# A fused four-layer transformer kernel on one NeuronCore: the ReLU feed-forward of chunks 1 to 3 is dealt out anew over the tanh attention stage

## The chip, the cores and the metric

The kernel runs on one core of a Trainium2 chip. The metric is the device time in microseconds, lower is better. TensorE (PE in the profile), VectorE (DVE), ScalarE (ACT), GpSimd (POOL) and the DMA queue of SyncE (SP) each execute their own list of instructions in order and meet only through semaphores.

## What is computed

Two sequences of 1024 positions and 256 features pass through four layers; each layer adds an attention over 77 context rows and then a feed-forward, both on the layer norm of x. The change touches the middle: the feed-forward of layer 1 and the attention of layer 2, with the feed-forward of layer 2 behind them.

```python
# L1 feed-forward: 256 -> 1024 -> 256
h = relu(ln(x) @ W1 + b1)
x = x + h @ W2 + b2
# L2 attention ("tangent" stage: additive attention through a tanh)
f = ln(x)
txt_proj = ctx @ Ws;  feat_proj = f @ W
h = tanh(txt_proj[:, None] + feat_proj[:, :, None] + b)   # every position x 77 rows x 256
rho = einsum('bftd,d->bft', h, w) + mask
att = softmax(rho);  txt_h = att @ ctx
x = x + tanh(txt_h @ Wcw + bcw) * f + tanh(txt_h @ Wcb + bcb)
# L2 feed-forward: 8 experts, weights by a routing function, silu(gate) * up
```

## The kernel before

The 2048 positions lie in four chunks of 512 (c = 0 to 3). `middle()` computes the three parts above as one stage. In it one list of steps, `order`, is written out once, and each engine walks the list and executes its own part of each step. Every step is put into the list with a number, its due time; the list is sorted by it. Due times are no times of the chip, they only set the order. A tanh step of chunk c has due time 40 c + k, k = 0 to 39, so the scale is "one tanh".

The steps, with the lines at which the profile shows them:

- `var`, `norm`, `turn`, `take`, `low` (kind 1, 2, 3: ahead of the ReLU layer, of the tanh, of the experts): the layer norm of a chunk. VectorE aggregates the statistics (L2164, L2166), GpSimd makes 1/sigma (L2077), VectorE normalises (L2174), TensorE transposes two halves (L1888), ScalarE copies each half out of the bank (L2006; L1998 for kind 2), VectorE takes the low part (L2180) and so frees the bank. All transposes, `feat`, `turn_rho` and `logits` share this one bank and one counter, so they come strictly in turn.
- `up1`, `relu1`, `down1` (m = 0 to 7): the ReLU layer in 8 pieces of 128 hidden units. `up1` is 6 matmuls of 512 columns on TensorE (each product is split into three, L281 to L283), `relu1` one operation on ScalarE (L2013), `down1` 4 matmuls of 256 columns (L1910, shown as 8 records). `h` is a ring of four. `add1` on VectorE (L2190) adds the sum to x behind the last down1 and takes new statistics (L2154).
- `feat`: two halves of feat_proj (L1920); VectorE copies each (`take_feat`, L2199).
- `pre`, `tanh`, `rho`: 40 groups of 3 or 4 context rows. For `pre` VectorE forms the sums (L2211); chunk 0 has 4 of 5 groups there, the others 2 of 5. `tanh` on ScalarE takes the sum (L2021), or makes it itself in 3 or 4 operations (L2028). `rho` on TensorE contracts them, 8 records for 4 rows (L1931). The ring of tanh results has four buffers: group k needs rho k - 4 done.
- `take_rho`, `turn_rho`, `soft`, `exp2`, `dots`, `gate`, `apply`: softmax, gates and the update of x for the chunk (VectorE L2216 to L2251, TensorE L1939, ScalarE L2033, L2038).
- `logits`, `up3`, `act3`, `mul3`, `down3`, `add3`, `route`, `hi3`, `lo3`: the experts, 16 pieces per chunk, from due time 49.6 on for chunk 0.

The lines that set the due times of the ReLU layer before:

```python
def F1(c):
    return (-60, -49, 2, 36)[c]
F1_STEP = (1, 1, 3.6, 1.2)
...
at = F1(c) + F1_STEP[c] * m
put(at, "up1", c, m)
put(at + 0.2, "relu1", c, m)
put(at + 2 * F1_STEP[c] + 0.1, "down1", c, m)
...
put(F1(c) + 10 * F1_STEP[c] + 0.3, "add1", c)
```

So chunks 0 and 1 go through the ReLU layer ahead of the first tanh (due time 0), chunk 2 is spread over the tanh of chunk 0, and chunk 3 lies around its end and in the first tanh of chunk 1.

Of the kernel before, what the change touches and what calls it, by code (L numbers as in the profile page):

```python
# [90 lines left out]
def build(nc, d, only=range(8)):  # L91
    ctx = ExitStack()
    with ctx:
# [1556 lines left out]
        def middle():  # L1650
# [83 lines left out]
            NG1, NG3 = 8, 16  # L1734
# [9 lines left out]
            def ahead_of_tanh(c, k):  # L1744
                return adder(c, k) != "scalar"
# [13 lines left out]
            def put(at, name, c, k=0):  # L1759
                order.append((at, len(order), name, c, k))  # L1760
# [5 lines left out]
            def put_normalise(kind, c, at, gap):  # L1766
                put(at, "var", c, kind)
                put(at + gap, "norm", c, kind)
                for kt in range(KT):
                    put(at + (2 + kt) * gap, "turn", c, (kind, kt))  # L1770
                    put(at + (2.1 + kt) * gap, "take", c, (kind, kt))
                    if kind != 2:
                        put(at + (2.5 + kt) * gap, "low", c, (kind, kt))

            def F1(c):
                return (-60, -49, 2, 36)[c]
            F1_STEP = (1, 1, 3.6, 1.2)

            def F3(c):
                return 40 * (c + 1) + 9.6  # L1780
            for c in range(NC):
                put_normalise(1, c, F1(c) - (6, 6, 3, 3)[c], 0.5)
                for m in range(NG1):
                    at = F1(c) + F1_STEP[c] * m
                    put(at, "up1", c, m)
                    put(at + 0.2, "relu1", c, m)
                    put(at + 2 * F1_STEP[c] + 0.1, "down1", c, m)
                put(F1(c) + 10 * F1_STEP[c] + 0.3, "add1", c)

                A = 40 * c  # L1790
                early = 49.6 if c == 0 else 9
                gap = 1.0 if c == 0 else 0.7
                put_normalise(2, c, A - early, gap)
                for e in range(KT):
                    put(A - early + (4 + e) * gap, "feat", c, e)
                    put(A - early + (4.3 + e) * gap, "take_feat", c, e)
                for k in range(NGR):
                    if ahead_of_tanh(c, k):
                        put(A + k - 1.5, "pre", c, k)
                    put(A + k, "tanh", c, k)  # L1800
                    put(A + (k | 1) + 1.2 + (0.9 if k < 2 else 0) + 0.01 * (k % 2), "rho", c, k)
                A += 40
                put(A + 1.0, "take_rho", c)
                put(A + 1.4, "turn_rho", c)
                put(A + 1.7, "soft", c)
                put(A + 2.4, "exp2", c)
                put(A + 2.9, "dots", c)
                put(A + 3.9, "gate", c)
                put(A + 4.2, "apply", c)
                put_normalise(3, c, A + 5.0, 1.1)  # L1810
                put(A + 9.2, "logits", c)
                put(A + 9.4, "tanh_logits", c)
                for m in range(NG3):
                    at = F3(c) + 2.5 * m
                    put(at, "up3", c, m)
                    put(at + 1.0, "act3", c, m)
                    put(at + 1.3, "mul3", c, m)
                    put(at + {NG3 - 2: 3.2, NG3 - 1: 1.6}.get(m, 5.1), "down3", c, m)
                    if m % 2:
                        put(at + 6.2, "add3", c, m // 2)  # L1820
                put(F3(c) + 0.5, "turn_logits", c)
                put(F3(c) + 0.8, "zone", c)
                put(F3(c) + 1.5, "exps3", c)
                for k in range(8):
                    put(F3(c) + 2.0 + k * 0.9, "route", c, k)
# [490 lines left out]
        def quantised(n):  # L2316
# [242 lines left out]
            def sp_store(eng):  # L2559
                for c in range(NC):  # L2560
# [7 lines left out]
                  lambda: feed_forward("f0_", 12, first_routed=4, experts=16, route=GroupRoute),  # L2568
                  lambda: attention(Attention("a1_", 1024, False, False, None, True)),
                  middle,  # L2570
                  lambda: attention(Attention("a3_", 256, True, False, -1e15, True)),
                  lambda: quantised("f3_")]
# [107 lines left out]
```

## Time and profile before

| | |
|---|---|
| median of 3 runs | 1603.37 us (1600.24 to 1605.0) |
| the profiled execution | 1602.08 us |
| its span | 1599.9 us |
| mean granted TensorE clock | 0.959 of full |
| busy: TensorE, VectorE, ScalarE, GpSimd | 1422.5, 1056.7, 846.4, 375.1 us |
| the middle stage in the trace | some 680 to 1335 us |

The rows below are from that profiled execution. A row of a timeline has the start, the duration of what is merged into it, the engine, line and operation, output and inputs, the count, and in brackets how long the engine had been idle and what released it. The ends of matmuls are modelled and overlap the next start; the distance between two starts says more than a duration. A row of the table by stretches has, for each engine, busy us in the stretch (and how many instructions), then the granted clock of TensorE.

### The profile page before, as it was taken

Reading aid. Unit: us, or ns where it says so; the run is one execution under the profiler, and the core shown is the slowest. Engines: PE = TensorE matmul, PEld = TensorE weight load, DVE = VectorE, ACT = ScalarE, POOL = GpSimd, SP = SyncE. Lnnn points to the kernel's source line nnn. Section 1 sums busy time; section 2 is a strip of 40 time slices with the busy share of each in tenths; the row PEclk is TensorE's granted clock in tenths of the full one; section 3 lists DMA queues with packets and bytes.
Section 4 is the critical chain, followed back from the end, with each engine's and each line's share of the span. In section 5 each row is a group of like instructions: output and inputs, shape, how many; then the busy total and the mean of one; then the engine's idle time right before and its main releaser. Section 6 shows DMA issues by size and latency. Waiting matters only on the chain. (4 is left out here: it accounts for less than half of the span.)

```text
span 1599.9 us, 23186 instructions
## 1 busy us (share of the span) xinstructions
PE 1422.5 (89%) x7864; PEld 1083.7 (68%) x7864; DVE 1056.7 (66%) x2384; ACT 846.4 (53%) x1562; POOL 375.1 (23%) x310
## 2 busy tenths in 40 slices
PE   6999968999998999787979899999999996899975
PEld 5777857888877898675336555565566785788842
DVE  4688866765675777623565766654765747799966
ACT  1566643222222665322987986785795111464575
POOL 1344444223222556310010000000000001366610
PEclk9999979999999999988999999999999999999988
DMA  8343120000000200130000000000000001000001
GB/s 259 125 116 79 32 106 1 1 1 0 0 0 1 78 0 0 65 126 0 1 0 1 1 1 1 1 1 1 1 1 1 1 1 57 1 1 1 1 1 52
DMA packets 33404, 44.62 MB, mean 28 GB/s; under 512 B 11779, under 2 KB 29317, under 8 KB 30758
## 3 DMA queue, kind: packets, MB, share of 16 engines
q1 hardware_dynamic: 33318, 43.51, 8.2%
q8 instruction: 50, 0.82, 0.2%
q14 instruction: 36, 0.29, 0.1%
HBM read 41.41 MB, written 2.10 MB: 27 GB/s over the span
## 5 line engine op out<-in xcount | busy, mean ns | idle before, releaser
L2028 ACT ACTIVATE a_ring<-a_fT,a_txt 128x512 f32<-128x512 f32 x306 | 194.2, 710 | 17.7 <-PE psum L1931 17.7
L1931 PE MATMUL psum<-a_ring,a_wide 128*32 128x512 f32 x1232 | 155.0, 606 | 8.9 <-ACT a_ring L2021 6.4
L2211 DVE TENSOR_SCALAR a_ring<-a_fT,a_txt 128x512 f32<-128x512 f32 x310 | 128.6, 481 | 50.4 <-PE psum L1931 50.2
L1115 POOL TENSOR_TENSOR a_pr<-a_pr,a_rs 128x1232 f32<-128x1232 f32 x48 | 108.1, 2252 | 207.3 <-DVE a_rs L851 207.3
L2021 ACT ACTIVATE a_ring<-a_ring 128x2048 f32<-128x2048 f32 (+1 forms) x80 | 146.5, 1849 | 18.4 <-DVE a_ring L2211 18.3
L2077 POOL TENSOR_TENSOR rstd<-ve,mhalf 128x4 f32<-128x4 f32 x12 | 12.7, 1057 | 548.4 <-DVE ve L2166 548.4
L1980 PE MATMUL psum<-f_wd,m_h 128*128 128x256 f32 x512 | 123.6, 385 | 7.2 <-DVE x L2291 7.1
L281 PE MATMUL psum<-a_A,a_lnT 128*128 (+2 forms) x288 | 113.7, 395 | 10.3 <-DVE a_lnT_lo L902 8.4
L1980 PEld LDWEIGHTS psum<-f_wd,m_h 128*128 128x128 f32 x512 | 97.4, 192 | 24.0 <-issue 8.4
L1003 ACT ACTIVATE a_pT<-psum 128x512 fp32r<-128x512 f32 (+1 forms) x144 | 65.1, 487 | 91.7 <-PE psum L756 91.3
L281 PE MATMUL psum<-a_VO,a_pT 128*128 128x256 f32 (+1 forms) x320 | 96.7, 302 | 15.6 <-DVE a_pT_lo L836 14.5
L1491 POOL TENSOR_TENSOR f_h_lo<-f_h,f_h_hi 128x512 fp32r<-128x512 f32 x48 | 63.8, 1330 | 166.4 <-ACT f_h_hi L1459 166.4
L282 PE MATMUL psum<-a_A_lo,a_lnT 128*128 (+2 forms) x288 | 102.2, 355 | 0.0
L283 PE MATMUL psum<-a_A,a_lnT_lo 128*128 (+2 forms) x288 | 102.0, 354 | 0.0
L1470 ACT ACTIVATE f_th<-psum 128x512 f32<-128x512 f32 x48 | 28.8, 600 | 133.3 <-PE psum L283 133.2
L1931 PEld LDWEIGHTS psum<-a_ring,a_wide 128*32 128x32 f32 x1232 | 33.6, 110 | 94.5 <-issue 61.8
L281 PE MATMUL psum<-m_lnT,f_wg_hi 128*128 128x512 f32 x192 | 89.7, 467 | 4.3 <-DVE m_lnT_lo L2180 4.2
L2291 DVE SCALAR_TENSOR_TENSOR x<-psum,f_cw,x 128x256 f32<-128x256 f32 x128 | 54.4, 478 | 56.0 <-PE psum L1980 55.9
L283 PE MATMUL psum<-a_VO,a_pT_lo 128*128 128x256 f32 (+1 forms) x320 | 91.4, 286 | 0.0
L282 PE MATMUL psum<-a_VO_lo,a_pT 128*128 128x256 f32 (+1 forms) x320 | 91.2, 285 | 0.0
L777 PE MATMUL psum<-a_VO,a_pT 128*128 (+3 forms) x320 | 77.5, 390 | 3.0 <-ACT a_pT L1003 3.0
L847 DVE TENSOR_REDUCE a_sm<-a_pr 128x16 f32<-128x1232 f32 (+1 forms) x48 | 61.1, 1274 | 28.7 <-ACT a_pr L1032 14.7
(329 smaller groups left out, 3711.5 us busy)
## 6 DMA issues: line engine op xcount, KB each, us to landing
a_fs<-in_fside SPq DMA_DIRECT2D x8, 1232.0 KB, 7.2
a_mk<-in_mask SPq DMA_DIRECT2D x4, 616.0 KB, 8.6
a_wk<-in_a_Wk SPq DMA_DIRECT2D x2, 1024.0 KB, 4.8
a_wv<-in_a_Wv SPq DMA_DIRECT2D x2, 1024.0 KB, 7.1
a_wqT<-in_a_WqT SPq DMA_DIRECT2D x2, 1024.0 KB, 9.1
a_wo<-in_a_Wo SPq DMA_DIRECT2D x2, 1024.0 KB, 10.8
x<-in_x SPq DMA_DIRECT2D x2, 1024.0 KB, 13.2
f_wg<-in_f_wg SPq DMA_DIRECT2D x1, 2048.0 KB, 8.5
```

The costliest lines, as they stand in the source:

```text
L281: eng.matmul(out, w_hi, v_hi, start=start, stop=False, skip_group_check=True)
L282: eng.matmul(out, w_hi, v_lo, start=False, stop=False, skip_group_check=True)
L283: return eng.matmul(out, w_lo, v_hi, start=False, stop=stop, skip_group_check=True)
L777: ins = eng.matmul(bank(5 + i, 0, D), pT[i][0:rows, r, :], v, start=r == 0, stop=r == NR - 1)
L1003: ins = eng.activation(pT[i][:, full[0]:full[-1] + 1, :].rearrange("p a n -> p (a n)"), psum[:, o:o + len(full) * P], ACT.Copy)
L1115: eng.tensor_tensor(v, v, rs[:, i, :].unsqueeze(2).broadcast_to([P, H, S2]), ALU.mult).then_inc(s["probs_done"], 1)
L1491: eng.tensor_tensor(h_lo[m % 4][:], h[m % 2][:], h_hi[m % 4][:].bitcast(F32), ALU.subtract).then_inc(lo_done, 1)
L1931: ins = eng.matmul(bank(RHO)[32 * q:32 * q + 32], wide[:, e, 31 - r:63 - r], ring[i % RING][:, q, :], start=k == 0, stop=r == last and e = ...
L1980: ins = eng.matmul(bank(O0 + q // 2, D * (q % 2), D), h[j % 4][:, P * q:P * q + P], d3[:, k, :], start=k % 2 == 0 and q % 2 == 0, stop=k % ...
L2021: eng.activation(to[:, 0:len(ts), :], to[:, 0:len(ts), :], ACT.Tanh).then_inc(tanh_done, 1)
L2028: ins = eng.activation(to[:, q, :], fT[c % 2][:, e, :], ACT.Tanh, bias=txt[:, e, col:col + 1])
L2211: ins = eng.tensor_scalar(ring[i % RING][:, q, :], fT[c % 2][:, e, :], txt[:, e, col:col + 1], None, ALU.add)
```

## The change

The due times of the ReLU layer alone are changed. Chunk 0 stays. Of chunk 1, up1 0 to 3 stay ahead of the tanh, and up1 4 to 7 go to 0.5, 2.5, 4.5 and 6.5, between the tanh of chunk 0. Chunks 2 and 3 start at 9 and 25 with steps of 1.9, one up1 and one down1 to about two tanh. Normalisation and `add1` of each chunk move along. No instruction is added or taken away.

```diff
-            def F1(c):
-                return (-60, -49, 2, 36)[c]
-            F1_STEP = (1, 1, 3.6, 1.2)
+            def up1_at(c, m):
+                if c == 0:
+                    return -60 + m
+                if c == 1:
+                    return -49 + m if m < 4 else 0.5 + 2 * (m - 4)
+                return (9, 25)[c - 2] + 1.9 * m
+
+            def down1_at(c, m):
+                if m + 2 < NG1:
+                    return up1_at(c, m + 2) + 0.1
+                return up1_at(c, NG1 - 1) + 0.1 + (m + 3 - NG1) * (1 if c == 0 else 1.9)
...
-                put_normalise(1, c, F1(c) - (6, 6, 3, 3)[c], 0.5)
+                put_normalise(1, c, up1_at(c, 0) - (6, 6, 3, 3)[c], 0.5)
                 for m in range(NG1):
-                    at = F1(c) + F1_STEP[c] * m
-                    put(at, "up1", c, m)
-                    put(at + 0.2, "relu1", c, m)
-                    put(at + 2 * F1_STEP[c] + 0.1, "down1", c, m)
-                put(F1(c) + 10 * F1_STEP[c] + 0.3, "add1", c)
+                    put(up1_at(c, m), "up1", c, m)
+                    put(up1_at(c, m) + 0.2, "relu1", c, m)
+                    put(down1_at(c, m), "down1", c, m)
+                put(down1_at(c, NG1 - 1) + 0.2, "add1", c)
```

The order on the engines shows it at three places. The changed file is seven lines longer ahead of them, so each line number behind the diff is seven higher.

VectorE, from the copy of feat of chunk 0 (a2_fT0) on; x and stats are add1 with its statistics, a2_ring0 to a2_ring3 the sums for the tanh, mv, ve and m_lnx the normalisation. Before:

```order
621 L2199 COPY a2_fT0_224<-psum 128x512 x2
622 L2190 TENSOR_TENSOR x_49<-x_49,psum 128x512 x2
623 L2154 BN_STATS stats_55<-x_49 128x6 x4
624 L2211 TENSOR_SCALAR a2_ring0_183<-a2_fT0_224,a2_txt_227 128x512 x4
625 L2162 MEMSET spare_62 128x1
626 L2164 BN_AGGR mv_57<-stats_55 128x2 x4
627 L2166 TENSOR_SCALAR ve_58<-mv_57 128x4
628 L2211 TENSOR_SCALAR a2_ring1_184<-a2_fT0_224,a2_txt_227 128x512 x4
629 L2174 TENSOR_SCALAR m_lnx_212<-x_49,mv_57,rstd_59 128x256 x4
```

The same place with the change:

```order
621 L2206 COPY a2_fT0_224<-psum 128x512 x2
622 L2218 TENSOR_SCALAR a2_ring0_183<-a2_fT0_224,a2_txt_227 128x512 x4
623 L2218 TENSOR_SCALAR a2_ring1_184<-a2_fT0_224,a2_txt_227 128x512 x4
624 L2218 TENSOR_SCALAR a2_ring2_185<-a2_fT0_224,a2_txt_227 128x512 x4
625 L2218 TENSOR_SCALAR a2_ring3_226<-a2_fT0_224,a2_txt_227 128x512 x4
...
636 L2218 TENSOR_SCALAR a2_ring3_226<-a2_fT0_224,a2_txt_227 128x512 x4
637 L2218 TENSOR_SCALAR a2_ring0_183<-a2_fT0_224,a2_txt_227 128x512 x4
638 L2197 TENSOR_TENSOR x_49<-x_49,psum 128x512 x2
639 L2161 BN_STATS stats_55<-x_49 128x6 x4
```

add1 of chunk 1 has moved from ahead of the first sum to behind the eleventh that VectorE makes (group 12), and the normalisation of chunk 2 from behind the first sum to around the eighth.

TensorE, from the last down1 ahead of feat (a_W) to the first rho (a_wide); f_wg_hi with m_lnT is up1, f_wd with m_h is down1. Before:

```order
1524 L1910 MATMUL psum<-f_wd,m_h_218 128x256 x4
1525 L1920 MATMUL psum<-a_lnT,a_W 128x512 x2
1526 L281 MATMUL psum<-m_lnT_214,f_wg_hi 128x512
...
1532 L1910 MATMUL psum<-f_wd,m_h_219 128x256 x4
1533 L1920 MATMUL psum<-a_lnT,a_W 128x512 x2
1534 L281 MATMUL psum<-m_lnT_214,f_wg_hi 128x512
...
1554 L1910 MATMUL psum<-f_wd,m_h_218 128x256 x4
1555 L1910 MATMUL psum<-f_wd,m_h_219 128x256 x4
1556 L1910 MATMUL psum<-f_wd,m_h_220 128x256 x4
1557 L1888 MATMUL psum<-ident,m_lnx 128x128 x8
```

With the change:

```order
1524 L1917 MATMUL psum<-f_wd,m_h_218 128x256 x4
1525 L1927 MATMUL psum<-a_lnT,a_W 128x512 x4
1526 L281 MATMUL psum<-m_lnT_214,f_wg_hi 128x512
...
1539 L1917 MATMUL psum<-f_wd,m_h_220 128x256 x4
1540 L1938 MATMUL psum<-a_ring_183,a_wide 32x512 x4
1541 L1938 MATMUL psum<-a_ring_184,a_wide 32x512 x4
1542 L1938 MATMUL psum<-a_ring_185,a_wide 32x512 x4
1543 L1938 MATMUL psum<-a_ring_226,a_wide 32x512 x4
1544 L281 MATMUL psum<-m_lnT_214,f_wg_hi 128x512
```

The two halves of feat now follow each other, and rho 0 to 3 come after two more up1 and down1 instead of behind the whole of chunk 1 and the first up1 of chunk 2 (that one is just past the rows of before).

ScalarE, around the softmax of chunk 0 (a2_rho is exp2, a2_g the gate, m_h0 to m_h3 are relu1, a2_ring are the tanh, m_lnT0 the copies ahead of the experts). Before:

```order
389 L2013 ACTIVATE m_h1_218<-psum,f1_b1_193 128x512
390 L2033 ACTIVATE a2_rho_232<-a2_rho_232 128x320
391 L2021 ACTIVATE a2_ring3_226<-a2_ring3_226 128x2048
392 L2013 ACTIVATE m_h2_219<-psum,f1_b1_193 128x512
393 L2038 ACTIVATE a2_g_240<-a2_g_240,a2_bc_195 128x4 x2
394 L2028 ACTIVATE a2_ring0_183<-a2_fT1_225,a2_txt_227 128x512 x4
395 L2013 ACTIVATE m_h3_220<-psum,f1_b1_193 128x512
396 L2028 ACTIVATE a2_ring1_184<-a2_fT1_225,a2_txt_227 128x512 x4
397 L2021 ACTIVATE a2_ring2_185<-a2_ring2_185 128x2048
398 L2028 ACTIVATE a2_ring3_226<-a2_fT1_225,a2_txt_227 128x512 x4
399 L2006 ACTIVATE m_lnT0_213<-psum 128x512
```

With the change:

```order
392 L2040 ACTIVATE a2_rho_232<-a2_rho_232 128x320
393 L2028 ACTIVATE a2_ring3_226<-a2_ring3_226 128x2048
394 L2045 ACTIVATE a2_g_240<-a2_g_240,a2_bc_195 128x4 x2
395 L2035 ACTIVATE a2_ring0_183<-a2_fT1_225,a2_txt_227 128x512 x4
396 L2035 ACTIVATE a2_ring1_184<-a2_fT1_225,a2_txt_227 128x512 x4
397 L2028 ACTIVATE a2_ring2_185<-a2_ring2_185 128x2048
398 L2035 ACTIVATE a2_ring3_226<-a2_fT1_225,a2_txt_227 128x512 x4
399 L2013 ACTIVATE m_lnT0_213<-psum 128x512
```

The relu of chunk 3 have left this place; they stand between the tanh of chunk 0 now.

## Rows read from the trace of the kernel before

**Rows 1.** The page, busy us (share of the span) xinstructions of each engine.
```profile
PE 1422.5 (89%) x7864; PEld 1083.7 (68%) x7864; DVE 1056.7 (66%) x2384; ACT 846.4 (53%) x1562; POOL 375.1 (23%) x310
```

**Rows 2.** Stretches: length; busy PE, PEld, DVE, ACT, POOL; PE clock, DMA.
```profile
740.00:760.00 20.00, 9.91 (x39) 7.65 (x38) 12.25 (x34) 6.86 (x6) 3.53 (x2) 0.69 0.00 0
...
764.43:812.02 47.59, 41.23 (x257) 18.39 (x253) 30.06 (x75) 46.41 (x42) 0.00 (x0) 0.96 0.00 1
...
840.00:860.00 20.00, 20.00 (x102) 12.58 (x101) 9.71 (x23) 16.15 (x21) 0.00 (x0) 1.00 0.01 2
...
1020.00:1080.00 60.00, 60.00 (x348) 35.81 (x347) 39.34 (x103) 55.47 (x76) 1.01 (x1) 1.00 0.00 1
```

**Rows 3.** Timeline of PE, 725 to 758 us, around feat of chunk 0.
```profile
725.88 1.88 PE L1920 MATMUL psum<-a_lnT,a_W 128*128 128x512 f32 x4
727.20 0.80 PE L281 MATMUL psum<-m_lnT,f_wg_hi 128*128 128x512 f32 x1
...
732.03 0.80 PE L281 MATMUL psum<-m_lnT,f_wg_hi 128*128 128x512 f32 x1
...
740.08 5.34 PE L1910 MATMUL psum<-f_wd,m_h 128*128 128x256 f32 x24
752.60 1.12 PE L1888 MATMUL psum<-ident,m_lnx 128*128 128x128 f32 x4 [7.18 <-DVE m_lnx L2174]
...
757.71 0.79 PE L281 MATMUL psum<-m_lnT,f_wg_hi 128*128 128x512 f32 x1 [1.41 <-DVE m_lnT_lo L2180]
```

**Rows 4.** Timeline of DVE, the same place.
```profile
727.80 0.69 DVE L2199 COPY a_fT<-psum 128x512 f32<-128x512 f32 x1 [9.13 <-PE psum L1920]
...
744.66 1.48 DVE L2190 TENSOR_TENSOR x<-x,psum 128x512 f32<-128x512 f32 x2 [11.34 <-PE psum L1910]
...
747.50 1.66 DVE L2211 TENSOR_SCALAR a_ring<-a_fT,a_txt 128x512 f32<-128x512 f32 x4
```

**Rows 5.** Timeline of ACT, first tanh, and the copy ahead of the experts.
```profile
749.20 1.91 ACT L2021 ACTIVATE a_ring<-a_ring 128x2048 f32<-128x2048 f32 x1 [8.23 <-DVE a_ring L2211]
...
760.68 0.69 ACT L2013 ACTIVATE m_h<-psum,f_b 128x512 f32<-128x512 f32 x1
761.26 1.90 ACT L2021 ACTIVATE a_ring<-a_ring 128x2048 f32<-128x2048 f32 x1
763.06 2.56 ACT L2028 ACTIVATE a_ring<-a_fT,a_txt 128x512 f32<-128x512 f32 x4
...
877.70 0.60 ACT L2006 ACTIVATE m_lnT<-psum 128x512 fp32r<-128x512 f32 x1 [0.28 <-PE psum L1888]
```

**Rows 6.** Waits of PE, 760 to 820 us: total, times, longest.
```profile
PE psum L1931 <- ACT a_ring L2021: 5.2, 6, 1.3
PE psum L1931 <- ACT a_ring L2028: 2.5, 3, 1.3
```

**Rows 7.** Timeline of PE: two rho, one up1, one down1, back to back.
```profile
861.31 1.92 PE L1931 MATMUL psum<-a_ring,a_wide 128*32 128x512 f32 x16
863.16 0.51 PE L281 MATMUL psum<-m_lnT,f_wg_hi 128*128 128x512 f32 x1
...
866.48 1.92 PE L1931 MATMUL psum<-a_ring,a_wide 128*32 128x512 f32 x16
```

**Rows 8.** Timeline of DVE, rho copy, apply and add1 of chunk 3.
```profile
854.57 0.69 DVE L2216 COPY a_rhoT<-psum 128x512 f32<-128x512 f32 x1 [6.56 <-PE psum L1931]
...
865.95 0.16 DVE L2245 TENSOR_TENSOR a_ga<-a_g,rstd 128x4 f32<-128x4 f32 x1 [2.65 <-ACT a_g L2038]
...
878.94 1.27 DVE L2190 TENSOR_TENSOR x<-x,psum 128x512 f32<-128x512 f32 x2
```

**Rows 9.** Timeline of PE, rho among waits; logits and first up3.
```profile
771.64 1.94 PE L1931 MATMUL psum<-a_ring,a_wide 128*32 128x512 f32 x8 [0.73 <-ACT a_ring L2021]
...
884.52 0.77 PE L281 MATMUL psum<-m_lnT,f_wr_hi 128*128 128x512 f32 x1 [4.41 <-DVE m_lnT_lo L2180]
...
887.22 0.53 PE L281 MATMUL psum<-m_lnT,f_wg_hi 128*128 128x512 f32 x1
```

## The prediction

> **What bounds the kernel now.** I began with the page: TensorE is busy for 89% of the span, the other engines for 66% and less [rows 1]. That is an average over six layers, and the diff touches one of them, the merged middle stage, so the next view is the table by stretches. It shows three regimes there. Around 740 to 760 us TensorE has 9.91 us of work in 20 at a mean clock of 0.69. From 764.43 to 812.02 ScalarE is busy for 46.41 of 47.59 us: the tanh of the first tangent chunk decides. From 840 on TensorE has 20.00 of 20, and it stays so, with ScalarE close behind: 60.00 and 55.47 us of 60 at 1020 to 1080 [rows 2]. What is to be won lies where TensorE waits before 887.22, when the last layer of the stage (up3) starts.
>
> The timeline of TensorE names the first wait. The second half of feat of chunk 0 ends at 732.03, but up1 and down1 of chunk 1 follow and fill TensorE until 740.08 + 5.34 = 745.4; then it waits 7.18 us for the transposes of chunk 2 [rows 3]. VectorE's timeline says why nobody else works meanwhile: add1 of chunk 1 stands ahead of the first tanh sum in its queue and waits 11.34 us, to 744.66, for the last down1; the sum starts at 747.50 [rows 4], and ScalarE's first tanh at 749.20, 8.23 us idle [rows 5]. So about 17 us pass in which the feature is ready and the engine that decides the next stretch has next to nothing to do. Inside that stretch TensorE waits nine times for ScalarE, 7.7 us in all, up to 1.3 us each [rows 6].
>
> **The change, part by part.** No instruction is added or removed in the stage. Up to the first half of feat (725.88) the order is as before. From there to up3 (887.22) TensorE executes the same set of instructions in both kernels, in another order: 20 up1, 22 down1, 48 rho, 3 halves of feat, nine groups of transposes, the logits. I price it in units of "two rho, one up1, one down1": back to back one lasts 866.48 - 861.31 = 5.17 us, of which the two rho take 863.16 - 861.31 = 1.85, the rest 3.32 [rows 7]. ScalarE's part in a unit is two tanh, 1.80 us each by their starts (2.45 where ScalarE makes the sums itself, one in five here: 2.56 in the row, 0.1 of it under its neighbour), and a relu of 0.58 [rows 5]: 4.2 to 4.8 us. Before, there were 3.6 tanh to one up1 and down1, and ScalarE decided; now there are two, and TensorE does.
>
> *Start of the tanh.* With up1 m = 4 of chunk 1 out of the way, feat's second half waits for the bank that VectorE frees: the copy starts at 727.80 and takes 0.69 [rows 4], so feat starts at 728.5 (before: 1.32 us ahead of 732.03, thus 730.7). That is a new wait of 1.3 us on TensorE. The copy of its result starts 727.80 - 725.88 = 1.92 later, at 730.4; the sum follows at once, add1 no longer stands in between, and the first tanh starts near 732.8, 16.4 us earlier than 749.20.
>
> *The first ten rho.* Content on TensorE from 728.5: feat 1.4, five units 25.9, two transposes 0.8, together 28.1. Waits: rho 3 can't run before 732.8 + 4 x 1.80 + 2 x 0.58, about 741.2, some 2.0 later than TensorE would be there. The transposes of chunk 2 now stand in a row with nothing between them: the second needs ScalarE's copy and VectorE's subtraction out of the same bank, 1.4 us, as the like waits of before [rows 3]. The normalisation itself is hidden behind up1 and down1 just ahead. Sum: 28.1 + 3.4 = 31.5, to 760.0.
>
> *Rho 10 to 39.* Fifteen units, 77.6 us; two feat halves and four transposes, 4.2; together 81.8, to 841.8. Waits: 1.7 at the transposes of chunk 3, 0.9 at those of chunk 1's second normalisation. Relu now stands in ScalarE's queue ahead of every second tanh and waits for an up1, so the two engines can hold each other up. The trace of before doesn't show this mixture. The bounds are nothing (the mixed stage at 1020 to 1080, where ScalarE has 92% and TensorE never waits [rows 2]) and 0.86 us per unit (7.7 us in nine waits [rows 6]), 13 us. ScalarE's share here is 0.81 to 0.93 of a unit, so I take a value near the first end: 1.6 us in all. Rho 39 is then done at 841.8 + 1.7 + 0.9 + 1.6 = 846.0; before it was so at 854.5, just ahead of VectorE's copy [rows 8], and six down1 and four up1 of chunk 3 were still to come, more than 15 us of TensorE work, which now lie inside.
>
> *From rho 39 to up3.* This is a chain: copy, transposes, softmax, gate, apply, statistics, normalise, transposes, logits. Before it lasted 887.22 - 854.57 = 32.7 us. (a) To the first operation of apply, 865.95 - 854.57 = 11.4 [rows 8]. The gate was late behind relu of chunk 3; now no relu is there, but add1 of chunk 3 stands ahead of the sums of the softmax on VectorE. It takes 2.84 with its statistics (744.66 to 747.50 [rows 4]), mostly while ScalarE is still on its third tanh. 9.9. (b) To ScalarE's copy of the first transpose, before 877.70 - 865.95 = 11.75 [rows 5, 8], with TensorE late behind units of chunk 3. Now ScalarE decides: four tanh must go ahead of the copy, 3 x 2.45 + 1.80, and one wait for VectorE. 9.4. (c) To up3, before 887.22 - 877.70 = 9.5; add1 (878.94 [rows 8]) is gone from between, half of it covered by the weight split. 8.2. Together 27.5, up3 at 873.5. Bounds: 24, what ScalarE's own instructions add up to with the logits, and 32.7 as before. The middle of the three steps is a sum of rows, so I stay with 27.5.
>
> *The clock.* TensorE has only about 13 us of work in these 27. After its 4.41 us wait at 884.52 six 512-column matmuls took 2.70 us, 0.45 each, at half of full clock; in the tanh stretch of before eight rho matmuls at 771.64 took 1.94 [rows 9], as long as sixteen take at full clock (1.92 [rows 7]). I add 1.7 us for transposes and the first part of up3 at the lower of the two levels: up3 at 875.2. What the cold matmuls at 757.71 cost before (0.79 us for the first [rows 3]) is saved in the units already. The Trainium skill, "TensorE: Matmul & The Clock Gate", section "HAM oscillation — how this bites in real kernels", says that work in bursts with waits between them is throttled anew at each wait, and the next burst starts cold. The trace agrees after long waits (0.69 at 740 to 760) and not for the short ones at 764 to 812; what it would give here is rival C.
>
> *Behind up3* the order is the same on all engines, and TensorE is full, so the shift is kept to the end: the weights of up3 were loaded long before, and the later loads are issued by program order. **Sum: 887.2 - 875.2 = 12.0 us.** Counted the other way, the 160.0 us from 727.2 to 887.2 held some 123.6 of content and 36.4 of waits and cold clock; now these are 1.3 + 3.4 + 4.2 + 14.1 + 1.7 = 24.7, a gain of 11.7. The profiled execution took 1602.08 us, 2.2 of it around the span; 1602.1 - 12.0 = 1590.1. The median of the three runs is 1.3 above it: 1591.4. I predict 1591.
>
> **Rivals.** (A) *A larger gain.* No mutual waits in the units and the chain down to ScalarE's 24 us: up3 at 842 + 24 = 866, a gain of 21, 1582. For it: TensorE never waits in the mixed stage. Against: VectorE's queue holds the chain up too. (B) *No change.* The two engines wait for each other at each relu as they did in the tanh stretch, 0.86 us per unit, 13 us: 1603. The wait of ScalarE takes the place of the one at 745. For it: 1.3 us waits are in rows 6; against: those come from a ScalarE that is busy for 98%. (C) *Slower.* TensorE now decides in the twenty units, so its clock counts there. The short waits (transposes, start of the tanh) drop it, and at the lower level a unit takes 3.7 for two rho, 2.7 for up1 and up to 3 for down1, 4.3 us more. Three such units eat the gain; five make it 21.5 - 12 = 9.5 slower, 1613. For it: the drop at 771.64 with waits of about 1 us [rows 6, 9]; against: TensorE had only rho there, and has three times that work per tanh pair now. This is what the rule of the Trainium skill would give if it held for short waits. (D) *The change doesn't do what it says*: feat's second half isn't early because its bank is late, and the tanh starts near 745. Then 3 to 4 us are left, 1599.
>
> **How the numbers follow.** Forecast 57% (gains of 6 to 17), A 15%, B 15%, C 8%, D 5%. A measurement of this kernel tells 0.3%, 4.8 us, from no change. Faster by more than that: the forecast but a sliver, and A, 0.71. Within: B, D and that sliver, 0.20. Slower: C and a tail of B, 0.09. The bounds of the terms allow gains from 0 (13 us of waits) to 21 or 22; so 1581 to 1603, which leaves out C and little else.
>
> **What would show it.** First tanh near 733; TensorE without a wait over 2 us between 742 and 845 and a clock of 1.00 there; rho 39 near 846; ScalarE busy and TensorE half idle between 846 and 874; up3 near 875; the distance from up3 to the end as before. I am wrong if cold matmuls stand in the units, or if up3 is not earlier although the tanh is.

## The result and the profile after

The changed kernel takes 1590.14 us, median of 12 runs (1582.87 to 1598.39); the kernel before 1603.37, median of 12. The ratio is 0.9923, 95% interval 0.9910 to 0.9936: 12.3 us faster, 10.3 to 14.4. Forecast were 1591 and a gain of 12.0.

The profiled execution took 1589.83 us, its span is 1587.7, against 1602.08 and 1599.9 before. The 12.2 us between the spans are not all where the prediction put them. I read both traces at the same operations: VectorE's copy of the first half of feat of chunk 0 (before [rows 4]), ScalarE's first tanh [rows 5], VectorE's copy of rho (rho 39 is done) [rows 8], the first up3 [rows 9].

| | before | after |
|---|---|---|
| copy of feat | 727.80 | 725.12 |
| from there to the first tanh | 21.4 | 5.2 |
| from the copy of feat to the copy of rho | 126.8 | 120.3 |
| from the copy of rho to up3 (the chain) | 32.7 | 29.5 |
| the stage, copy of feat to up3 | 159.4 | 149.8 |
| up3 to the end of the span | 712.7 | 712.8 |

So the stage gave 9.6 us. Another 2.7 lie ahead of it, in code that is the same in both. They arise within the first 50 us. Two early rows of TensorE's timeline, before and then after:

```profile
8.36 7.04 PE L433 MATMUL psum<-ctxT,a_wk 128*128 128x154 f32 x32 [8.36 <-DMA a_kvb<-in_a_bk]
...
24.58 7.45 PE L501 MATMUL psum<-a_BDK,a_wqT 128*128 128x154 f32 x32 [3.26 <-DVE a_wqT L453]
```

```profile
8.41 5.99 PE L433 MATMUL psum<-ctxT,a_wk 128*128 128x154 f32 x32 [8.41 <-DMA a_kvb<-in_a_bk]
...
23.68 4.44 PE L501 MATMUL psum<-a_BDK,a_wqT 128*128 128x154 f32 x32 [3.26 <-DVE a_wqT L453]
```

The first 32 matmuls took 1 us less, the later 32 took 3 us less. The granted clock from 24 to 33 us was 0.62 before and 1.00 after, so this is TensorE's clock and not the order of the program. The first matmul of a_A starts at 46.7 against 43.0 us; 1 us of that difference is lost again before the copy of feat. In the twelve profiles of this study the copy of feat lies anywhere from 725.09 to 730.17 us. The stretch behind up3, also the same code in all, lasts 708.7 to 715.5 us in them. That it agrees to 0.1 us in this pair is partly chance.

The waits of TensorE between 727 and 880 us after: total, times, longest. The rows for this stretch of before had 7.7 us at the normalisation (7.18 of it in [rows 3]) and 7.7 at the tanh [rows 6] among them.

```profile
PE psum L1938 <- ACT a_ring L2035: 4.8, 3, 3.2
PE psum L281 <- DVE m_lnT_lo L2187: 3.6, 1, 3.6
PE psum L1895 <- DVE m_lnT_lo L2187: 3.4, 2, 1.7
PE psum L1938 <- ACT a_ring L2028: 2.8, 3, 1.3
PE psum L1895 <- DVE m_lnx L2181: 1.3, 1, 1.3
PE psum L1927 <- ACT a_lnT L2005: 0.9, 1, 0.9
```

The long wait for the normalisation of chunk 2 is gone. The start of the tanh after, on VectorE (timeline):

```profile
725.12 0.69 DVE L2206 COPY a_fT<-psum 128x512 f32<-128x512 f32 x1 [9.15 <-PE psum L1927]
727.89 0.69 DVE L2206 COPY a_fT<-psum 128x512 f32<-128x512 f32 x1 [2.08 <-PE psum L1927]
728.61 6.43 DVE L2218 TENSOR_SCALAR a_ring<-a_fT,a_txt 128x512 f32<-128x512 f32 x16
```

The first tanh on ScalarE, timeline after:

```profile
730.32 1.92 ACT L2028 ACTIVATE a_ring<-a_ring 128x2048 f32<-128x2048 f32 x1 [7.96 <-DVE a_ring L2218]
```

The first sum follows the second copy at once; add1 no longer stands between (before, add1 ran at 744.66 and the sum followed at 747.50 [rows 4]). Then TensorE, timeline after, at the transposes of chunk 2 and over two units behind them:

```profile
746.56 1.89 PE L1917 MATMUL psum<-f_wd,m_h 128*128 128x256 f32 x8
748.28 0.60 PE L1895 MATMUL psum<-ident,m_lnx 128*128 128x128 f32 x4
750.60 0.63 PE L1895 MATMUL psum<-ident,m_lnx 128*128 128x128 f32 x4 [1.72 <-DVE m_lnT_lo L2187]
...
756.34 1.93 PE L1938 MATMUL psum<-a_ring,a_wide 128*32 128x512 f32 x16
...
761.52 1.92 PE L1938 MATMUL psum<-a_ring,a_wide 128*32 128x512 f32 x16
...
766.69 1.92 PE L1938 MATMUL psum<-a_ring,a_wide 128*32 128x512 f32 x16
```

A unit of two rho, one up1 and one down1 lasts 5.18 and 5.17 us here, as in [rows 7]: TensorE waits for nobody. The table by stretches after (columns as in [rows 2]):

```profile
740.00:760.00 20.00, 18.28 (x107) 11.24 (x107) 11.90 (x33) 16.90 (x18) 3.37 (x2) 1.00 0.00 1
760.00:780.00 20.00, 20.00 (x117) 10.96 (x116) 12.02 (x31) 16.62 (x15) 0.00 (x0) 1.00 0.00 1
...
840.00:860.00 20.00, 14.71 (x93) 7.34 (x94) 15.29 (x44) 16.79 (x26) 0.00 (x0) 0.95 0.01 1
860.00:880.00 20.00, 15.13 (x70) 7.14 (x68) 11.08 (x34) 16.36 (x21) 1.01 (x1) 0.71 0.00 1
```

The idle and cold stretch has moved. It was 740 to 760, at 0.69; now TensorE is full there, and thin between 846 and 875, with its clock down to 0.71. The timeline of TensorE in the chain:

```profile
857.41 1.32 PE L1938 MATMUL psum<-a_ring,a_wide 128*32 128x512 f32 x8 [3.16 <-ACT a_ring L2035]
859.87 1.94 PE L1938 MATMUL psum<-a_ring,a_wide 128*32 128x512 f32 x8 [1.13 <-ACT a_ring L2035]
863.08 1.11 PE L1895 MATMUL psum<-ident,m_lnx 128*128 128x128 f32 x4 [1.28 <-DVE m_lnx L2181]
864.13 3.64 PE L1938 MATMUL psum<-a_ring,a_wide 128*32 128x512 f32 x16
867.70 0.94 PE L1895 MATMUL psum<-ident,m_lnx 128*128 128x128 f32 x4
872.23 0.76 PE L281 MATMUL psum<-m_lnT,f_wr_hi 128*128 128x512 f32 x1 [3.58 <-DVE m_lnT_lo L2187]
...
874.92 0.51 PE L281 MATMUL psum<-m_lnT,f_wg_hi 128*128 128x512 f32 x1
```

Sixteen rho matmuls take 3.64 us here and 1.92 in a unit.

### The profile page after: what moved, and what is told of

The parts are those of the page before. It is cut to its first block and busy times, and to the rows that moved or that the text cites. A ratio compares the mean times of both kernels' runs of the same rounds, so it can differ in the third digit from the quotient of the medians.

```text
span 1587.7 us, 23182 instructions
## 1 busy us (share of the span) xinstructions
PE 1419.6 (89%) x7860; PEld 1079.1 (68%) x7864; DVE 1057.4 (67%) x2384; ACT 846.0 (53%) x1562; POOL 374.5 (24%) x310
## 5 line engine op out<-in xcount | busy, mean ns | idle before, releaser
L2084 POOL TENSOR_TENSOR rstd<-ve,mhalf 128x4 f32<-128x4 f32 x12 | 12.3, 1026 | 537.6 <-DVE ve L2173 537.6
```

## The experiments

In each I read "the stage" (copy of feat to up3) and its two parts (to the copy of rho, and the chain) from the profile, since the medians have the scatter ahead of the stage and behind it in them. Differences between edited kernels rest on one profile each; the medians are given beside them.

**The same kernel again.** No edit.

> The changed kernel once more, unaltered. In the two profiles at hand the stage from VectorE's copy of feat of chunk 0 to the first up3 became 159.4 - 149.8 = 9.6 us shorter, while the whole became 12.2 us shorter; the other 2.7 us lie ahead of that copy (727.80 against 725.12 us), in code that the change does not touch. Theory: those 2.7 us are the scatter of the initial loads, so this profile shows 149.8 +- 0.5 us for the stage and anything from 724 to 729 us for the copy, and the median gain is 9 to 12 us. Rival: the change moves something ahead of the stage too; then the copy is at 725 us again and the median gain 12 to 13 us.

Measured: 1591.0 us, ratio 0.9925 [0.9906, 0.9943]. Stage 149.80, its parts 120.32 and 29.48: to 0.02 us what the first profile of the changed kernel had. The stage is reproducible far below the scatter of the whole. The copy of feat lies at 725.33 again, so this run alone doesn't tell scatter from effect. The later runs do: all kernels below are the same up to there, and it lies at 726.56, 728.99, 730.17, 726.40, 727.33, 727.65, 726.05, 725.09 and 728.84 in them. Nearly the whole width is met by edits that change nothing ahead of it. It goes with TensorE's clock in part: in the four profiles with a granted clock of 1.00 from 24 to 33 us the first matmul of a_A starts at 43.0 to 43.3 us, in the eight with 0.62 to 0.81 at 45.2 to 46.7.

**Only chunk 1.**

```diff
                 if c == 1:
                     return -49 + m if m < 4 else 0.5 + 2 * (m - 4)
-                return (9, 25)[c - 2] + 1.9 * m
+                return 9 + 2.8 * m if c == 2 else 36 + 1.2 * m
...
-                return up1_at(c, NG1 - 1) + 0.1 + (m + 3 - NG1) * (1 if c == 0 else 1.9)
+                return up1_at(c, NG1 - 1) + 0.1 + (m + 3 - NG1) * (1, 1.9, 2.8, 1.2)[c]
...
-                put(down1_at(c, NG1 - 1) + 0.2, "add1", c)
+                put(down1_at(c, NG1 - 1) + (0.2 if c < 3 else 1.4), "add1", c)
```

> Only the first half of the change: up1 4 to 7 of chunk 1 go among the tanh of chunk 0. Chunk 2 keeps wide steps (from 9 on in steps of 2.8 instead of 2 and 3.6, since it must come behind chunk 1), chunk 3 its old place and steps (36, 1.2). Theory (the gain is the earlier first tanh): first tanh 16 us earlier; 4 more up1 and 6 more down1 before rho 39, 16 us of TensorE work of which about 10 fill its waits; rho 39 about 10 us earlier than before, chain behind it as before, 32.7 us. Gain 8 to 12 us, the stage 148 to 151 us. Rival (the even steps of chunks 2 and 3 are what matters, since they fill TensorE and free the chain): less than half of it, 0 to 4 us.

Measured: 1587.24 us, ratio 0.9910 [0.9884, 0.9937]; stage 147.8, parts 115.8 and 31.9. As the theory has it, and at its far end (the stage is 0.2 below the range): 11.7 us less than before, 2.0 more than the whole change gives. Rho 39 comes 11.0 us earlier, with the first tanh 16.2 us earlier. The steps of chunk 2 had to move with chunk 1, so the two are not separated here; the next run shows that new steps of chunks 2 and 3 alone gain nothing. So the earlier first tanh is the gain, as far as these two runs tell.

**Only chunks 2 and 3.**

```diff
                 if c == 1:
-                    return -49 + m if m < 4 else 0.5 + 2 * (m - 4)
-                return (9, 25)[c - 2] + 1.9 * m
+                    return -49 + m
+                return (2, 20)[c - 2] + 1.9 * m
...
-                return up1_at(c, NG1 - 1) + 0.1 + (m + 3 - NG1) * (1 if c == 0 else 1.9)
+                return up1_at(c, NG1 - 1) + 0.1 + (m + 3 - NG1) * (1 if c < 2 else 1.9)
```

> Only the second half of the change: chunk 1 stays wholly ahead of the tanh, chunks 2 and 3 go through in steps of 1.9 from 2 and 20 on. Theory (the earlier first tanh is the gain): the first tanh stays near 749 us; the sixteen units fill TensorE, the chain behind rho 39 is some 3 us shorter. Gain 1 to 5 us, the stage 154.5 to 158.5 us. Rival (the even steps are what matters): 7 us or more.

Measured: 1601.87 us, ratio 0.9994 [0.9981, 1.0007]; stage 160.0, parts 131.6 and 28.4. Both accounts miss: it is 0.6 us longer than before, not shorter. The chain is 4.3 us shorter, since no unit stands in it; rho 39 is 4.8 us later, since all units stand ahead of it. The even steps of chunks 2 and 3 move time from the chain into the units and gain nothing. TensorE's timeline there has the wait of before, unchanged:

```profile
753.77 1.11 PE L1895 MATMUL psum<-ident,m_lnx 128*128 128x128 f32 x4 [7.18 <-DVE m_lnx L2181]
756.39 1.09 PE L1895 MATMUL psum<-ident,m_lnx 128*128 128x128 f32 x4 [1.50 <-DVE m_lnT_lo L2187]
```

**Relu one tanh later.**

```diff
-                    put(up1_at(c, m) + 0.2, "relu1", c, m)
+                    put(up1_at(c, m) + (0.2 if up1_at(c, m) < 0 else 1.2), "relu1", c, m)
```

> The changed kernel with each relu of the interleaved pieces one tanh later in ScalarE's queue (up1 + 1.2 instead of + 0.2), so that ScalarE no longer waits for the up1 just issued. In the changed kernel ScalarE waits 0.9 us at nearly every relu, TensorE hardly ever for it. Theory (TensorE decides in the units, ScalarE's waits cost nothing): the same as the changed kernel, the stage 149.8 +- 1 us. Rival (the two engines hold each other up at the relu): 3 to 8 us shorter.

Measured: 1591.12 us, ratio 0.9931 [0.9911, 0.9951], no difference from the changed kernel (1591.0 beside it). In the profile the stage is 147.5, 2.3 less, 2.1 of it ahead of the copy of rho. That lies between the two accounts. The waits of TensorE that shrank are one at the start of the tanh (1.31 to 0.74 us), one of 0.50 in the units (gone), those at the transposes of chunks 2 and 3 (1.72 to 1.50 each) and at feat of chunk 1 (0.90 to 0.69): 1.7 us. ScalarE's own waits at the relu, 0.9 us at most of them in the changed kernel, cost little: they are 19.4 us in sixteen waits up to rho 39, and to remove them is worth 2 us at most.

**Transposes pulled apart.** Two rho come between the two transposes of chunks 2 and 3.

```diff
-                put_normalise(1, c, up1_at(c, 0) - (6, 6, 3, 3)[c], 0.5)
+                put_normalise(1, c, (up1_at(0, 0) - 6, up1_at(1, 0) - 6, 3.3, 19.3)[c], 0.5 if c < 2 else 1.0)
```

> The changed kernel with the two transposes of each of chunks 2 and 3 (ahead of the ReLU layer) pulled apart, so that two rho lie between them in TensorE's queue instead of nothing. In the changed kernel TensorE waits 1.72 us at each of the two places. Theory (TensorE decides in this stretch, so its waits are worth their length): the stage from the copy of feat to up3 is 2.5 to 3.5 us shorter than the 149.8 of the changed kernel. Rival (ScalarE decides there, the waits are hidden): no shorter.

Measured: 1587.62 us, ratio 0.9907 [0.9888, 0.9926]; stage 143.35, 6.45 less: twice what was expected. 3.4 of it are the two waits, to the tenth: rho 39 comes 3.4 us earlier. They are gone from the trace, and the theory holds. The other 3.0 are in the chain (26.44 for 29.47), whose order this edit doesn't touch. TensorE's timeline of this kernel in the chain:

```profile
855.28 1.84 PE L1938 MATMUL psum<-a_ring,a_wide 128*32 128x512 f32 x8 [3.16 <-ACT a_ring L2035]
857.73 1.59 PE L1938 MATMUL psum<-a_ring,a_wide 128*32 128x512 f32 x8 [0.61 <-ACT a_ring L2035]
860.94 0.66 PE L1895 MATMUL psum<-ident,m_lnx 128*128 128x128 f32 x4 [1.62 <-DVE m_lnx L2181]
861.52 1.92 PE L1938 MATMUL psum<-a_ring,a_wide 128*32 128x512 f32 x16
863.62 0.63 PE L1895 MATMUL psum<-ident,m_lnx 128*128 128x128 f32 x4 [0.17 <-DVE m_lnT_lo L2187]
867.99 0.47 PE L281 MATMUL psum<-m_lnT,f_wr_hi 128*128 128x512 f32 x1 [3.73 <-DVE m_lnT_lo L2187]
...
869.75 0.63 PE L281 MATMUL psum<-m_lnT,f_wg_hi 128*128 128x512 f32 x1
```

Up to the normalisation (859.50 here, 861.64 in the changed kernel) the two chains agree to 0.01 us: 16.19 us each from the copy of rho. Then the same sixteen rho matmuls take 1.92 us for 3.64, and the six of the logits 1.76 (867.99 to 869.75) for 2.69. The order is the same, the waits for the normalisation and for the low part differ by 0.3 us and less, and the clock is another. Why it had come back here is not shown. This measures the clock term of the chain: 3.0 us, and a little more for a chain that is warm to its end, since the last two of the six matmuls are slow here too (the mean granted clock from 867 to 872 us is 0.71).

**Filler.** A matmul that nobody reads, behind each of the first eight rho of chunk 1.

```diff
                         ins.then_inc(rho_done, 1)
+                        if c == 1 and k < 8:
+                            eng.matmul(bank(G0 + k % 4), Wg[:, 0, 0:P], fT[1][:, 0, :], start=True, stop=True)
```

> The changed kernel with one matmul of 512 columns (f32) more behind each of the first eight rho of chunk 1, into a bank that nobody reads: TensorE has more work in the thin stretch between rho 39 and up3, about 0.7 us each. It tests the 1.7 us that the prediction put on TensorE's clock there. Theory: the granted clock stays near 1.0 between 845 and 875 us, and the way from the copy of rho to up3 shrinks from 29.5 to 27.5 to 28.5 us. Rival (the way is set by ScalarE and VectorE, the clock costs nothing): 29.5 us as before; or longer, since the transposes wait behind the added work.

Measured: 1592.52 us, ratio 0.9936 [0.9921, 0.9952]; stage 149.4, chain 29.1: 0.4 us less than without, between the two accounts and outside the range of the theory. Up to the second transpose the clock did stay up, at 1.00 from 850 to 873 us:

```profile
865.28 0.66 PE L1895 MATMUL psum<-ident,m_lnx 128*128 128x128 f32 x4 [1.09 <-DVE m_lnx L2183]
865.86 1.07 PE L1938 MATMUL psum<-a_ring,a_wide 128*32 128x512 f32 x8
867.91 1.06 PE L1938 MATMUL psum<-a_ring,a_wide 128*32 128x512 f32 x8
869.87 0.60 PE L1895 MATMUL psum<-ident,m_lnx 128*128 128x128 f32 x4
874.05 0.77 PE L281 MATMUL psum<-m_lnT,f_wr_hi 128*128 128x512 f32 x1 [3.58 <-DVE m_lnT_lo L2189]
```

But the second transpose comes 869.87 - 847.64 = 22.2 us behind the copy of rho as in the changed kernel (867.70 - 845.45), because the filler stands in TensorE's queue ahead of it. One filler takes 1.06 us of the queue, and two rho start 2.05 us apart instead of 1.82. What the clock gave, the filler took. And in the 3.58 us wait for the low part the clock fell all the same: the logits took 2.70. A wait of this length did not always do so: in the run before, the first four matmuls of the logits came at full speed behind 3.73 us of waiting. The warm clock was worth something only where it cost no place in the queue. By itself this run can't tell the two accounts apart; the one before does.

**Balanced.** Wider steps, so that part of chunk 3 falls into the chain.

```diff
-                return (9, 25)[c - 2] + 1.9 * m
+                return (9, 28)[c - 2] + 2.4 * m
...
-                return up1_at(c, NG1 - 1) + 0.1 + (m + 3 - NG1) * (1 if c == 0 else 1.9)
+                return up1_at(c, NG1 - 1) + 0.1 + (m + 3 - NG1) * (1, 1.9, 2.0, 0.7)[c]
...
-                put(down1_at(c, NG1 - 1) + 0.2, "add1", c)
+                put(down1_at(c, NG1 - 1) + (0.2 if c < 3 else 1.4), "add1", c)
```

> Chunk 1 as in the changed kernel, chunk 2 from 9 and chunk 3 from 28 on in steps of 2.4 instead of 1.9, so that 17 instead of 20 up1 lie ahead of rho 39 and three up1 and five down1 behind it, where TensorE has 14 us to spare. Theory (TensorE decides up to rho 39, the chain of softmax and normalisation decides behind it): rho 39 about 7 to 9 us earlier than in the changed kernel, the chain 2 to 3 us longer; the stage 143.5 to 146 us, 4 to 6 us less than 149.8. Rival (what moves into the chain lengthens it by as much): 149 us or more.

Measured: 1586.29 us, ratio 0.9896 [0.9878, 0.9915]; stage 144.5, within the expected range, but by other terms. Rho 39 is 3.1 us earlier instead of 7 to 9, and the chain 2.2 us shorter instead of 2 to 3 longer. Rho 39 gains so little for two reasons. The edit moved less than was expected of it: the up1 with due time 40.0 and the down1 with 40.1 still stand ahead of rho 39, whose due time is 40.2, so two up1 and four down1 lie in the chain, against none and two in the changed kernel. That takes 2 x 3.32 = 6.6 us out of the stretch to rho 39, not 10. And TensorE has three waits that the changed kernel has not, 3.8 us, for one of 1.72 that is gone. By these numbers 1.4 us stay unexplained.

```profile
799.14 0.66 PE L1895 MATMUL psum<-ident,m_lnx 128*128 128x128 f32 x4 [1.08 <-DVE m_lnx L2181]
...
815.17 1.07 PE L1938 MATMUL psum<-a_ring,a_wide 128*32 128x512 f32 x8 [1.58 <-ACT a_ring L2028]
817.41 1.12 PE L1895 MATMUL psum<-ident,m_lnx 128*128 128x128 f32 x4 [1.18 <-DVE m_lnx L2181]
```

With wider steps the normalisation of chunk 3 and the second one of chunk 1 come closer to each other, and VectorE is late for both. The chain is shorter ahead of apply alone. From the copy of rho to the first operation of apply it takes 852.23 - 844.89 = 7.3 us instead of 9.5. The exponent of the softmax on ScalarE, in the changed kernel and then here, shows where it comes from:

```profile
850.88 0.46 ACT L2040 ACTIVATE a_rho<-a_rho 128x320 f32<-128x320 f32 x1
```

```profile
848.64 0.47 ACT L2040 ACTIVATE a_rho<-a_rho 128x320 f32<-128x320 f32 x1 [1.34 <-DVE a_rho L2234]
```

It starts 3.75 us behind the copy instead of 5.43: ScalarE is no longer late with the tanh ahead of it, it even waits. The other 0.5 is add1, which no longer stands among the sums. From the normalisation to up3 the way takes 13.25 us here and 13.28 there, although TensorE's clock is up (the first transpose took 0.60 us): the second transpose waits 1.17 us for the low part, which now stands behind add1 on VectorE.

**Balanced, transposes apart.** The edits of the two kernels above, the transposes of chunk 3 from 23.3 on.

> Steps of 2.4 for chunks 2 and 3 and the transposes of both chunks pulled apart, each as in the two kernels above. Theory: the two gains add up nearly, the stage 141 to 144 us, 15 to 18 us less than the 159.4 of the kernel before. Rival (with wider steps ScalarE decides up to rho 39, so the waits at the transposes are hidden): the same as with the steps of 2.4 alone.

Measured: 1580.24 us, ratio 0.9862 [0.9841, 0.9883]; stage 139.7, parts 112.4 and 27.3. It is 1.3 us better than the expected range and 19.7 us shorter than before. The waits at the transposes were not hidden by ScalarE: the part to the copy of rho is 4.8 us shorter than with the steps of 2.4 alone. This beats both kernels: against the changed kernel the intervals of the ratios, 0.9841 to 0.9883 and 0.9910 to 0.9936, don't meet.

**The same with the late relu.**

```diff
-                    put(up1_at(c, m) + 0.2, "relu1", c, m)
+                    put(up1_at(c, m) + (1.2 if 0 < up1_at(c, m) < 38 else 0.2), "relu1", c, m)
```

> Steps of 2.4, the transposes pulled apart, and besides each relu one tanh later in ScalarE's queue (up1 + 1.2) as long as it stands ahead of rho 39. A single late relu shortened the stage of the changed kernel by 2.3 us in its profile, which the median of its runs did not show. Theory (the relu ahead of a tanh does hold TensorE up a little): the stage 137 to 139 us, 1 to 3 us less than the 139.7 without it. Rival (those 2.3 us came from the place of few waits that the other edits have removed already): 139.7 +- 0.7.

Measured: 1579.75 us, ratio 0.9850 [0.9829, 0.9871]; stage 139.8. The rival holds: nothing more. The waits for tanh shrink from four to three short ones, and a wait of 2.61 us for the normalisation ahead of the tanh of chunk 1 takes their place:

```profile
810.01 0.88 PE L1895 MATMUL psum<-ident,m_lnx 128*128 128x128 f32 x4 [2.61 <-DVE m_lnx L2181]
```

**add1 of chunk 3 put back.**

```diff
-                put(down1_at(c, NG1 - 1) + 0.2, "add1", c)
+                put(down1_at(c, NG1 - 1) + (0.2 if c < 3 else 6.1), "add1", c)
```

> The changed kernel with add1 of chunk 3 put back from between the sums of the softmax to where it was before (due time 48.3), on VectorE's queue behind the low part of the first transpose. It measures the term (a) of the prediction. Theory: the softmax is ready 1 to 2 us earlier (the sums no longer wait behind 2.6 us of add1), but ScalarE's four tanh then decide as before, and add1 stands ahead of the low part that the logits wait for; the way from the copy of rho to up3 29.5 +- 1 us, the stage 149.8 +- 1. Rival (add1 in the softmax is what keeps the chain long): 2 us or more shorter.

Measured: 1590.3 us, ratio 0.9918 [0.9900, 0.9936]; stage 148.4, chain 28.0, 1.4 us less, a little past the end of the theory's range. Softmax to apply takes 858.20 - 849.20 = 9.0 us instead of 9.5, the whole to the normalisation 15.7 instead of 16.2. The other 0.9 is TensorE's clock: behind the normalisation the first transpose starts as late as in the changed kernel (1.44 us), but the sixteen rho take 3.00 us for 3.64, and the transpose behind them is faster too.

```profile
867.38 3.00 PE L1938 MATMUL psum<-a_ring,a_wide 128*32 128x512 f32 x16
870.30 0.66 PE L1895 MATMUL psum<-ident,m_lnx 128*128 128x128 f32 x4
```

So add1 among the sums cost 0.5 us; that the clock came back earlier because of it is not shown.

## Why the prediction was right, and where its sum was not

The number was right within 1 us, the gain in the profile (12.2) within 0.2; but of the 12.0 us forecast for the stage 9.6 came, and 2.7 came from ahead of it, by TensorE's clock in the first 50 us. The two errors cancelled, and that was luck. Step by step, times counted from the copy of feat:

- *Start of the tanh*: forecast 732.8 - 727.8 = 5.0, measured 5.2; the new wait of TensorE for the bank is there, 0.78 in the trace (the modelled end of the matmul hides the rest). Right. The run with chunk 1 alone shows that this step carries the whole gain.
- *The first ten rho*: forecast 32.2, measured 758.19 - 725.12 = 33.1. The waits were where I put them (0.54 and 1.31 for the tanh, 1.72 at the transposes, forecast as 1.4); the sum was 0.9 short.
- *Rho 10 to 39*: forecast 86.0, measured 845.32 - 758.19 = 87.1. A unit takes 5.17 us as costed. The rivals' mutual waits hardly exist: one of 0.50 us in fifteen units. Late relu took 2.1 us off the two steps together, more than the 1.6 us that I had allowed for mutual waits in one of them.
- *The chain*: forecast 27.5 and 1.7 for the clock, 29.2; measured 29.5. Of its three steps (a) 9.5 for 9.9, (b) 864.32 - 854.94 = 9.4 for 9.4, (c) 10.6 for 8.2 plus the clock. The split between order and clock was off: with transposes pulled apart the same order takes 26.4 at a clock that is mostly up, and there (c) takes 7.6. So **the clock term was mis-sized, 3.0 us instead of 1.7**, and (a) and (c) were 0.4 and 0.6 too long, which hides most of it.
- **The step that failed** is the sum to rho 39, 118.2 forecast and 120.3 measured, 2.1 us short; with the 0.3 of the chain it makes up the 2.4 us that the stage fell short. Counted from start to start, the mis-sized term is the transposes with the halves of feat between them. The units were right: the fifteen of rho 10 to 39, with the waits inside them, took 79.0 us for 79.2 forecast. But the transposes of chunk 2, from their first start to the next rho, took 751.16 - 748.28 = 2.9 us, forecast 0.8 + 1.4 = 2.2. In rho 10 to 39 the transposes of chunk 3 (2.9), those of chunk 1 (0.4 + 1.5) and the two halves of feat (1.9 + 1.4) took 8.1 us, forecast 4.2 + 1.7 + 0.9 = 6.8. That is 2.0 of the 2.1. The prediction added a short content to the wait in brackets, and both come from rows whose ends are modelled. TensorE after, at the transposes of chunk 3:

```profile
793.32 0.60 PE L1895 MATMUL psum<-ident,m_lnx 128*128 128x128 f32 x4
795.64 0.63 PE L1895 MATMUL psum<-ident,m_lnx 128*128 128x128 f32 x4 [1.72 <-DVE m_lnT_lo L2187]
796.20 1.92 PE L1938 MATMUL psum<-a_ring,a_wide 128*32 128x512 f32 x16
```

- *Ahead of the stage and behind up3* I forecast no change. Behind up3 it is so in this pair (712.7 and 712.8), but the stretch scatters by 7 us over the twelve profiles. Ahead of the stage the code is the same, and the place of the copy scatters by 5 us.
- *Rivals.* (A) and (D) did not occur. (B) is refuted as a mechanism that eats the gain; what is left of it is 2 us. (C): the clock stayed at 1.00 in every stretch of 20 us from 720 to 840, also at the waits of 1.3 and 1.7. Within the stage it fell only in the thin chain, with a mean of 0.63 from 857 to 875. The trace of before was not quite as clean as the prediction says: among the short waits the clock was down from 771.64 to about 774.5 [rows 9]. The Trainium skill ("TensorE: Matmul & The Clock Gate", section "HAM oscillation — how this bites in real kernels") says that waits between bursts throttle TensorE anew and that the next burst starts cold. The traces agree with it in the chain and not for the short waits between units, and in the chain not every time. The run with chunk 1 alone waited 4.41 us ahead of the logits, as the kernel before did [rows 9], and its first three matmuls of the six still came at full speed:

```profile
872.33 0.47 PE L281 MATMUL psum<-m_lnT,f_wr_hi 128*128 128x512 f32 x1 [4.41 <-DVE m_lnT_lo L2187]
872.64 0.40 PE L282 MATMUL psum<-m_lnT_lo,f_wr_hi 128*128 128x512 f32 x1
```

What the prediction did not see is that the change has two halves with unlike effects: 11.7 us from chunk 1, and nothing from chunks 2 and 3 (0.6 us longer alone, 2.0 longer on top of the first half). Taking the last units of chunk 3 out of the chain lengthened the stretch to rho 39 and left TensorE with 19.85 us of work in the 30 from 845 to 875, at a mean clock of 0.78. The prediction had both numbers, 14.1 us of waits there and 3.3 us for an up1 with a down1, and did not draw the conclusion.

What stays open: the gain of the whole, by the ratio of the runs, is 1 us smaller to 4 us larger than that of the stage in one profile (12.3 against 9.6 here, 22.1 against 19.7 for the balanced kernel with its transposes apart). The scatter ahead of the stage (5 us) and behind it (7 us) is wide enough for that. Which part of it sits in the medians, one profile per kernel can't tell.

## What to carry to other kernels

When one queue order serves several engines, look for the operation that is ready and stands behind a wait it does not need: here a sum for the tanh behind an add1, which kept the first tanh back by 16 us on the engine that decides next. Then deal the filler work by what each stretch has to spare, not evenly: here the chain of small dependent steps took two up1 and two down1 more and grew no longer, while an up1 with a down1 costs 3.3 us of TensorE in the stretch that TensorE fills. And keep two steps that share a bank apart in the queue: 3.4 us for one changed line.

## What the runs showed of the hardware that was not expected

The cost of TensorE's clock to a chain of dependent small steps shows only when two traces of the same order are laid side by side: 3.0 us of 29.5, two thirds of it in two transposes and sixteen rho matmuls (3.64 us for 1.92), one third in the six matmuls of the logits (2.69 for 1.76). Whether the clock falls at a wait is not settled by the wait: behind 4.41 us the six matmuls of the logits were slow from the first in the kernel before and from the fourth with chunk 1 alone. And work added to keep the clock up, 1.06 us behind each rho, bought 0.4 us at most and slowed the whole by nothing that the median can show (1592.5 against 1590 to 1591): it delayed the transposes by as much as the clock sped them. The scatter ahead of the stage is in part the same clock: one group of 32 matmuls within the first 50 us took 7.45 us in the profile before and 4.44 us after, at a granted clock of 0.62 and 1.00 from 24 to 33 us, in code that is the same.
